# Ranks of odd and even quads in two PSUM banks, and TensorE's side work two quads at a time

## What was changed

The ranks of even quads are kept in bank 0 and of odd quads in bank 7. What was `rebase(q)` is `settle(q)`: it brings the other bank, which holds the state of the quad before last, up to the ranks that quad q + 1 starts from, by three matmuls (rest of quad q - 1, its mark off, and all of quad q) where there were two. It waits for the positions of quad q - 1. TensorE ranks two quads, then does the side work of both. VectorE makes the one-hots two quads ahead, in a ring of six. The sigmoids of the gates are written back to SBUF, since bank 7 isn't free for them; a wait on the buffer goes with that.

```diff
--- before.py
+++ after.py
@@ -39,7 +39,8 @@
 GATHERS = 15
 TABLE_LEAD = 4
 INDEX_RING = 8
-HOT_RING = 5
+HOT_RING = 6
+HOT_AHEAD = 2
 COUNT_RING = 4
 SIGNAL_QUADS = 2
 LOAD_AHEAD = 4
@@ -293,7 +294,7 @@
         iota_n = piece_ring[:, 1, :, :].rearrange("p k f -> p (k f)")[:, 0:P]
 
         bank = [ctx.enter_context(nc.psum_tensor(f"bank{i}", [P, 512], F32)) for i in range(8)]
-        ps_rank = bank[0][:, 0:SW * QUAD]
+        ps_rank = [bank[b][:, 0:SW * QUAD] for b in (0, 7)]
         ps_total = bank[1]
 
         ps_piece = [[bank[2], bank[3]] if s == 0 else [bank[2], bank[3], bank[5]] for s in range(NS)]
@@ -304,7 +305,6 @@
         ps_y = bank[6:8]
         ps_degree = [bank[look_bank[k]][:, D:D + LOC] for k in range(NW)]
         ps_look = [bank[look_bank[k]][0:NODE_P, 0:D] for k in range(NW)]
-        ps_gate = bank[7][0:NODE_P, 0:2 * D]
 
         s_src_in = sem("s_src_in")
         s_dst_in = sem("s_dst_in")
@@ -774,10 +774,10 @@
                 dve.wait_ge(s_gate, w + 1)
                 yield
                 need(m)
-                m = mark(v.tensor_tensor(row, ps_gate[:, 0:D], row, ALU.add))
+                m = mark(v.tensor_tensor(row, gate[0:NODE_P, b, 0:D], row, ALU.add))
                 yield
                 need(m)
-                v.tensor_tensor(row, ps_gate[:, D:2 * D], row, ALU.add).then_inc(s_node, 1)
+                v.tensor_tensor(row, gate[0:NODE_P, b, D:2 * D], row, ALU.add).then_inc(s_node, 1)
                 yield
 
             def node(w, parts):
@@ -821,18 +821,19 @@
 
             def hot_rows(q):
                 if q >= HOT_RING:
-                    dve.wait_ge(s_rank, q - HOT_RING + 2)
+                    dve.wait_ge(s_rank, q - HOT_RING + 3)
                 hot_tiles(hot_w[:, q % HOT_RING, :, :, :], src_w, q, SW).then_inc(s_hot_w, 1)
 
             keys(0)
             for h in range(quad0[1]):
                 totals(h)
             starts(0)
-            hot_rows(0)
+            for q in range(HOT_AHEAD):
+                hot_rows(q)
             dve.wait_ge(s_made, 4)
             for q in range(NQ):
-                if q + 1 < NQ:
-                    hot_rows(q + 1)
+                if q + HOT_AHEAD < NQ:
+                    hot_rows(q + HOT_AHEAD)
                 for what, s, i in side[q] + (after if q == NQ - 1 else []):
                     if what == "keys":
                         keys(s)
@@ -880,7 +881,7 @@
                 act.wait_ge(s_rank, q + 1)
                 if q >= 1:
                     act.wait_ge(s_index, q)
-                part = ps_rank.rearrange("p (g w t) -> p g w t", g=2, t=2)
+                part = ps_rank[q % 2].rearrange("p (g w t) -> p g w t", g=2, t=2)
                 for t in range(QUAD):
                     last = a.activation(junk[:, t, :], part[:, t // 2, :, t % 2], ACT.Relu, bias=mark_col[:, :],
                                         accum_out=pos_f[:, q % 4, t:t + 1])
@@ -944,9 +945,7 @@
                         a.activation(normed[0:NODE_P, b, :], base[0:NODE_P, order[w] % ROW_SLOTS, :], ACT.Relu, bias=shift[0:NODE_P, w:w + 1],
                                      scale=rstd[0:NODE_P, 2, w:w + 1]).then_inc(s_norm, 1)
                         act.wait_ge(s_pre, s + 1)
-                        if s >= 1:
-                            act.wait_ge(s_node, s)
-                        a.activation(ps_gate, gate[0:NODE_P, b, :], ACT.Sigmoid).then_inc(s_gate, 1)
+                        a.activation(gate[0:NODE_P, b, :], gate[0:NODE_P, b, :], ACT.Sigmoid).then_inc(s_gate, 1)
             def bias(w):
 
                 act.wait_ge(s_summed, piece0[NS - 1] + ahead + w + 1)
@@ -999,22 +998,37 @@
                 t_.matmul(ps_total[:, 0:C], ones_f[0:SW, 0:1].to_broadcast([SW, P]), step[0:SW, 0:C], start=True,
                           stop=True).then_inc(s_window_of, 1)
 
+            def hot_of(q):
+                return hot_w[:, q % HOT_RING, :, :, :].rearrange("p g w t -> p (g w t)")
+
+            def begin(s, to):
+                t_.matmul(to, ident[:, :], start_of[:, s % 2, :].rearrange("p (w g t) -> p g w t", g=2, t=2),
+                          start=True, stop=True)
+
             def rank(q):
                 s = segment_of(q)
                 if q == quad0[s]:
                     pe.wait_ge(s_starts, s + 1)
-                    t_.matmul(ps_rank, ident[:, :], start_of[:, s % 2, :].rearrange("p (w g t) -> p g w t", g=2, t=2),
-                              start=True, stop=True)
+                    if q >= 2:
+                        pe.wait_ge(s_pos, q - 1)
+                    begin(s, ps_rank[q % 2])
                 pe.wait_ge(s_hot_w, q + 1)
-                hot = hot_w[:, q % HOT_RING, :, :, :].rearrange("p g w t -> p (g w t)")
-                t_.matmul(ps_rank, before_b[:, :], hot, start=False, stop=True,
+                t_.matmul(ps_rank[q % 2], before_b[:, :], hot_of(q), start=False, stop=True,
                           skip_group_check=True).then_inc(s_rank, 1)
 
-            def rebase(q):
-                pe.wait_ge(s_pos, q + 1)
-                hot = hot_w[:, q % HOT_RING, :, :, :].rearrange("p g w t -> p (g w t)")
-                t_.matmul(ps_rank, after_b[:, :], hot, start=False, stop=False, skip_group_check=True)
-                t_.matmul(ps_rank, unmark_b[:, :], hot, start=False, stop=True, skip_group_check=True)
+            def settle(q):
+
+                s, to = segment_of(q), ps_rank[(q + 1) % 2]
+                if q + 1 == quad0[s + 1]:
+                    return
+                if q >= 1:
+                    pe.wait_ge(s_pos, q)
+                if q == quad0[s]:
+                    begin(s, to)
+                else:
+                    t_.matmul(to, after_b[:, :], hot_of(q - 1), start=False, stop=False, skip_group_check=True)
+                    t_.matmul(to, unmark_b[:, :], hot_of(q - 1), start=False, stop=False, skip_group_check=True)
+                t_.matmul(to, ones_b[:, :], hot_of(q), start=False, stop=True, skip_group_check=True)
 
             def piece(s, c):
                 n = piece0[s] + c
@@ -1076,8 +1090,7 @@
 
             for h in range(quad0[1]):
                 totals(h)
-            for q in range(NQ):
-                rank(q)
+            def side_work(q):
                 for what, k, late in side[q]:
                     if what == "look":
                         look(k, late)
@@ -1090,8 +1103,16 @@
                         count(s)
                     elif what == "piece":
                         piece(s, i)
-                rebase(q)
+
+            for q0 in range(0, NQ, 2):
+                for q in range(q0, min(q0 + 2, NQ)):
+                    if q >= 1:
+                        settle(q - 1)
+                    rank(q)
+                for q in range(q0, min(q0 + 2, NQ)):
+                    side_work(q)
             pe.wait_ge(s_z_in, NW)
+            pe.wait_ge(s_pos, NQ)
             for b in range(2):
                 last = t_.matmul(ps_y[b][0:NODE_P, 0:D], ident[:, 0:NODE_P], rows_b[:, 4, :], start=True, stop=True)
             last.then_inc(s_y_bank, 1)
```

## The program it belongs to

```python
def gnn(x, edge_index, edge_attr, voronoi_values, centralities, z_in, z_out, W_cent, b_cent, W_vor, b_vor, W_sum, b_sum):
    src, dst = edge_index[0], edge_index[1]
    in_deg = jnp.minimum(segment_sum(ones, dst, num_nodes), 511)
    out_deg = jnp.minimum(segment_sum(ones, src, num_nodes), 511)
    edge_proj = edge_attr @ W_sum + b_sum
    sum3d = segment_sum(edge_proj, src, num_nodes)
    cent_term = sigmoid(centralities @ W_cent + b_cent)
    vor_term = sigmoid(voronoi_values @ W_vor + b_vor)
    return x + z_in[in_deg] + z_out[out_deg] + cent_term + vor_term + sum3d

def reference(...):
    h = maximum(layernorm(x), 0.0)
    return x + gnn(h, ...)
```

## Baseline

| | before |
|---|---|
| median time, 3 runs | 2384.05 us (2382.47 to 2385.95) |
| profiled execution, its own time | 2383.7 us |
| its span | 2381.9 us |
| TensorE matmul busy | 1736.1 us, 73% |
| VectorE busy | 1775.8 us, 75% |
| ScalarE busy | 902.7 us, 38% |
| GpSimd busy | 1731.8 us, 73% |
| mean busy share of TensorE, 1000 to 2000 us | 78% |

### One profiled run, no edit

One profiled execution on the slowest core, in us unless ns is written; L12 is line 12 of the kernel. 1 busy time (PEld: TensorE's weight loads), 2 busy tenths in 40 slices (PEclk: granted clock), 3 DMA queues, 4 the chain that ended last, 5 costly groups with the idle time before them and its releaser, 6 DMA issues.

```text
span 2381.9 us, 43804 instructions
## 1 busy us (share of the span) xinstructions
PE 1736.1 (73%) x10099; PEld 1349.8 (57%) x10099; DVE 1775.8 (75%) x5652; ACT 902.7 (38%) x4498; POOL 1731.8 (73%) x1769
## 2 busy tenths in 40 slices
PE   5657666666667576688777777679777678769887
PEld 2235445544455454476566666567666567658666
DVE  8846677887888663389778778779876678769767
ACT  3523333444444453243433444534333324310333
POOL 5777777777777777777777777777777777760766
PEclk7857776777665688699999889789999989989988
DMA  5356544444444445598777777579777688867998
GB/s 141 107 149 195 157 128 138 128 131 133 128 134 131 135 144 162 159 276 236 222 230 217 203 214 213 168 221 271 231 217 216 193 244 260 243 200 213 246 258 217
DMA packets 487360, 453.18 MB, mean 190 GB/s; under 512 B 64739, under 2 KB 449909, under 8 KB 487100
## 3 DMA queue, kind: packets, MB, share of 16 engines
q1 hardware_dynamic: 417854, 314.06, 48.5%
q0 software_dynamic: 65952, 123.52, 15.8%
q10 hardware_dynamic: 3294, 12.80, 1.6%
HBM read 320.32 MB, written 129.73 MB: 189 GB/s over the span
## 4 chain that ended last, share of the span: by engine, by line
POOL 53%; issue 20%; DMA 13%; PE 7%; DVE 3%; ACT 3%; SPq 1%; DVEq 0%; POOLq 0%; ACTq 0%
POOL sorted L542 52%; DMA edge_ring<-in_edge_attr_dram 5%; DMA sorted<-edge_ring,pos_i 4%; PE bank L1033 3%; DMA edge_ring<-in_L_gnn_z_out_dram,out_i 3%; ACT junk L885 2%; POOL edge_ring L553 1%; DVE hot_n L695 1%; PE bank L1049 1%; DVE acc L722 1%; PE bank L1068 1%; SPq L434 0%; PE bank L979 0%; ACT bank L949 0%; PE bank L1016 0%
## 5 line engine op out<-in xcount | busy, mean ns | idle before, releaser
L542 POOL DMA_INDIRECT sorted<-edge_ring,pos_i x1660 | 1604.7, 967 | 524.8 <-issue 490.7
L1033 PE MATMUL bank<-piece_ring,hot_n 128*125 128x129 f32 x5320 | 839.5, 306 | 146.9 <-DVE hot_n L695 127.5
L1033 PEld LDWEIGHTS bank<-piece_ring,hot_n 128*125 128x125 f32 x5320 | 754.1, 208 | 265.8 <-DVE hot_n L695 222.5
L695 DVE SCALAR_TENSOR_TENSOR hot_n<-bank,wkey,piece_ring 128x250 f32<-128x250 f32 x1330 | 625.6, 471 | 304.4 <-DMA piece_ring<-sorted 270.8
L885 ACT ACTIVATE junk<-bank,mark_col 128x100 bf16<-128x100 f32 x1664 | 543.5, 337 | 182.6 <-PE bank L1010 181.4
L900 ACT ACTIVATE edge_ring<-key_f 128x5 f32<-128x5 f32 x332 | 69.7, 210 | 1069.0 <-DMA edge_ring<-in_edge_attr_dram 1062.6
L1016 PE MATMUL bank<-hot_w,after_b 128*128 128x400 bf16 x416 | 164.3, 395 | 386.3 <-ACT junk L885 386.0
L722 DVE TENSOR_TENSOR acc<-bank,acc 125x129 f32 x1330 | 376.9, 283 | 51.9 <-issue 27.9
L885 ACT ACTIVATION_READ_ACCUMULATOR junk<-bank,mark_col 128x1 f32 x1664 | 333.4, 200 | 0.0
L1016 PEld LDWEIGHTS bank<-hot_w,after_b 128*128 128x128 bf16 x416 | 44.4, 107 | 429.2 <-ACT junk L885 428.4
L1068 PE MATMUL bank<-dst_parts,hot_dh 128*125 128x256 f32 x800 | 226.6, 434 | 12.0 <-DVE hot_dh L796 11.9
(11 more groups left out here) (109 smaller groups left out, 1303.2 us busy)
## 6 DMA issues: line engine op xcount, KB each, us to landing
piece_ring<-sorted SPq DMA_DIRECT2D x1330, 130.0 KB
edge_ring<-in_edge_attr_dram SPq DMA_DIRECT2D x332, 320.0 KB, 3.8
sorted<-edge_ring,pos_i POOLq DMA_INDIRECT x1660
base<-in_x_dram SPq DMA_DIRECT2D x20, 560.0 KB
out_dram<-base ACTq DMA_DIRECT2D x19, 560.0 KB
out_dram<-base SPq DMA_DIRECT2D x9, 560.0 KB
base<-out_dram SPq DMA_DIRECT2D x9, 560.0 KB
edge_ring<-in_L_gnn_z_out_dram,out_i POOLq DMA_INDIRECT x100, 7.4
```

Of the source, the lines that this page charges most:

```text
L542: g.indirect_dma_start(rows, bass.IndirectOffsetOnAxis(index, 0), edge_ring[:, slot, at, :], None).then_inc(s_scatter[slot], 16)
L695: v.scalar_tensor_tensor(out=hot_n[:, n % HOT_SLOTS, 0:G, :], in0=iota_ps.unsqueeze(1).to_broadcast([P, G, LOC]), scalar=wkey[:, s % 2, c: ...
L1033: last = t_.matmul(to, hot_n[:, n % HOT_SLOTS, k, :], piece_ring[:, n % PIECE_SLOTS, k, 0:SUM], start=(k == 0), stop=(k == ROW_GROUPS[s] - 1))
```

## On the chip

About level: a run takes 0.32% more time than it did.

| | before | after |
|---|---|---|
| median time, 10 runs each | 2384.11 us (2382.46 to 2387.3) | 2392.59 us (2389.04 to 2395.19) |
| ratio, 95% interval | | 1.0032 [1.0022, 1.0042] |
| span of the profiled execution | 2381.9 us | 2387.8 us |

The change made the kernel slower: by 8.5 us at the medians, with a ratio of 1.0032 clear of 1. The profiled execution of after is one of the faster ones; its span is 5.9 us above that of before.

What follows compares the result with a forecast made beforehand. The prediction took GpSimd's scatters to bound the kernel and summed 2384 - 0 + 0, perhaps a microsecond or two less from steadier supply. It expected 2383 us, range 2372 to 2394.

Steps and rivals of the forecast that it cites:

- GpSimd bounds the kernel where the change acts: Before the last scatter starts: scatters 1604.7 us and idle time 524.8 us make 2129.5 of 2133.0 us.
- None of it lies on GpSimd's path: 0 us there: TensorE's loop: dropping the wait for a quad's own positions and adding a matmul changes GpSimd's path by 0 us.
- One more bf16 matmul a quad, about 161 us of TensorE: TensorE's rank loop: about 415 x 0.389 us more work, which fits because TensorE is 73% busy.
- The gates in SBUF change 100 ScalarE writes and 200 VectorE adds, off the path too: Gate work on ScalarE and VectorE: moving it to SBUF was taken to lie off GpSimd's path.
- The forecast way to slower: TensorE leaves more last pieces after the last scatter, or GpSimd waits at segment changes: 15 us, 2398 us; slower 0.22.
- some 248 us: After the last scatter: the last segment's chain of pieces, from 2138.4 us on, with its code the same.
- The range: Whole kernel: 2372 to 2394 us around an expected 2383 us; within 0.2% had chance 0.53.
- 386.3 us of TensorE: Idle time before the rebase matmuls: called real, but with the loop held back by GpSimd, not the other way round.

Runs made afterwards that it cites:

- gates alone: The kernel before with sigmoids written back to SBUF, so the 200 gate adds read two SBUF tensors: 2391.68 us against 2383.04, ratio 1.0042.
- rank part alone: The whole change, but the 200 gate adds read a constant 1.0 from PSUM in place of the gates: 2383.83 us against 2383.04 before, ratio 1.0003.

## Looking back

### Why the prediction was wrong

**The main cause.** The gates in SBUF make the 200 gate adds on VectorE read two SBUF tensors, and a scatter on GpSimd that starts while such an instruction runs takes longer. GpSimd's scatters are the critical path from 22 to 2138 us, so each lengthening of one goes straight into the time: they were busy 1604.7 us before and 1609.5 us after, and the last one started 4.8 us later. With only the gates moved to SBUF the kernel was 8.6 us slower (ratio 1.0042 [1.0029, 1.0055]), as much as with the whole change (8.5 us); with the whole change but a PSUM constant in place of the gates as the adds' input the ratio was 1.0003 [0.9994, 1.0011].

**How the price arises.** Three timelines show the two sides. They are of the whole change and of two kernels made to test it: one is the whole change with three more waits per node window between its VectorE instructions, the other the kernel before with 300 more adds (results unused, 125x256 f32, two SBUF inputs), three in a row without waits. First, the whole change with L780, the second gate add:

```profile
510.29 0.49 DVE L780 TENSOR_TENSOR base<-gate_normed,base 125x256 f32<-125x256 f32 x1
...
510.32 0.95 POOL L542 DMA_INDIRECT sorted<-edge_ring,pos_i  x1 [0.30 <-issue]
```

The add begins 0.03 us ahead of the scatter. The scatter has its usual 0.95 us, and the add takes 0.49 instead of 0.42. Next, the change with waits between the instructions, where L783 is the second gate add:

```profile
623.67 0.42 DVE L783 TENSOR_TENSOR base<-gate_normed,base 125x256 f32<-125x256 f32 x1
...
623.80 1.13 POOL L542 DMA_INDIRECT sorted<-edge_ring,pos_i  x1 [0.30 <-issue]
```

Here the add began 0.13 us ahead and ends 0.29 us after the scatter's start, and the scatter takes 0.17 us more. And the kernel with three more adds without waits, of which one is under way at the scatter's start:

```profile
616.52 1.10 DVE L781 TENSOR_TENSOR gate_normed<-rows_b 125x256 f32<-125x256 f32 x3
616.90 1.22 POOL L542 DMA_INDIRECT sorted<-edge_ring,pos_i  x1 [0.30 <-issue]
```

The row merges three adds. The second is the one under way at the scatter's start; it ends 0.39 us after that start, and the scatter takes 0.26 us over 0.96.

Counted over the whole traces, for the instructions of the gates and the layer norm and for the added ones: where one with two SBUF inputs began more than 0.07 us ahead of a scatter and ended more than 0.13 us after its start, the scatter took 0.958 us plus that end less 0.124 us. This holds within 0.02 us for 57 of 59 such scatters before, 70 of 76 after, and 86 of 86 in the kernel before with 400 more adds of two SBUF inputs, each behind a wait. Where an instruction with one input in PSUM and one in SBUF lay over a scatter's start in the same way, 622 times in the kernel before, no scatter took over 0.978 us. That is the direct comparison in one trace, beside the two kernels above.

The other side shows where a VectorE add with two SBUF inputs began between 0.07 us ahead of a scatter and 0.04 us behind its start. In the kernel with 400 adds behind waits 49 of 55 such adds ended between 0.450 and 0.462 us after the scatter's start; with one input in PSUM, 64 of 68 adds that began there ended before 0.450 us. An add takes 0.42 us, so it was held until about 0.03 us after the scatter's start (an estimate from these two numbers), and no longer: of the adds with two SBUF inputs that began 0.04 to 0.5 us after a scatter's start, 97 in the trace of after, none took over 0.44 us. In this window the scatter mostly wasn't longer, but it could be when a second such instruction, right ahead of the first, was still running: in the trace of after at 12 of 29 instructions that began in the window behind another (the gate arguments counted too), against none of 36 that began there alone. The scatter at 561.75 is of this kind, for L761 runs until 561.82. What decides between the 12 and the other 17 is open.

So whichever side has begun holds the other off. The Trainium skill, SBUF — State Buffer, section "SBUF: two separate sides", states that VectorE and GpSimd share a port pair as an exclusive lock, which a VectorE instruction with two SBUF inputs takes against a GpSimd instruction that reads SBUF. The trace agrees in the exclusion; that GpSimd holds it for its whole instruction is not what these rows show, since adds that began 0.04 us after a scatter's start ran at their usual length inside its 0.958 us.

Two SBUF inputs are not the only form that does this. Early in the kernel, while the keys are made, casts and `tensor_scalar` instructions of 829 or 832 columns with a single input in SBUF lengthened scatters too: the `tensor_scalar` at L612 lengthened two scatters of the kernel before by 0.38 us each. Over the eight traces 27 of 27 scatters over whose start such a cast or `tensor_scalar` (828 to 832 columns) lay, from over 0.07 us ahead to over 0.15 us behind, followed the same formula within 0.02 us (counted above 0.962 us in the kernel with 300 more adds, where that is the median), while none of 125 scatters with a `bn_stats` of 256 columns over its start did.

**Why the price per instruction varied.** By the formula above, an instruction costs only if a scatter starts while it runs, more than 0.12 us before its end. Scatters start every 1.26 us. Each of the following figures is the time above 0.958 us of all 1660 scatters, and behind it the part in scatters that had an instruction of the second column running 0.12 us after their start.

| kernel | instructions with two SBUF inputs | above 0.958 us | of it with one running |
|---|---|---|---|
| before | 300 | 14.4 us | 9.9 us |
| whole change | 500 | 19.2 us | 12.9 us |
| gates alone | 500 | 20.3 us | 15.1 us |
| rank part alone | 300 | 15.4 us | 10.5 us |
| whole change, waits between | 500 | 21.6 us | 15.8 us |
| before and 400 adds behind waits | 700 | 14.8 us | 10.2 us |
| before and 400 adds with an input in PSUM | 300 | 13.5 us | 8.1 us |
| before and 300 adds without waits | 600 | 30.4 us | 22.0 us |

(The second column takes the gate arguments L761, the layer-norm add L773, the gate adds and the added ones; the instructions of the keys and of the starts of segments are left out, and 4.0 to 5.5 us of the excess lies before 400 us in every kernel.)

Of the 16.0 us of the last row against the first, 12.1 us thus stand beside a running instruction, 40 ns for each of the 300 adds. Of the 400 adds behind waits, 33 lay over a scatter's start and 43 began just at one (0.07 us ahead to 0.04 behind); spread evenly over the 1.26 us it would be about 71 and 35 (an estimate from the 0.425 us of an add and these bounds). They cost little partly because few lay over a start, and partly by chance elsewhere: the scatters under the 200 gate arguments (L761) had 6.7 us of excess before and 3.7 us in that kernel, which hides some 3 us. The adds' place in time isn't a result of their being held: the 400 adds with an input in PSUM, which hold nothing up and aren't held, stood at the same places, 23 over a start and 45 just at one. What in the order of VectorE's work sets it stays open; no run shifted it by itself.

**The steps of the prediction.**

- That GpSimd bounds the kernel where the change acts: right. It is busy or in its own gap from the first to the last scatter in both kernels, 524.8 us of gaps and waits in each.
- "None of it lies on GpSimd's path: 0 us there", said of TensorE's part: right. With the gate adds reading a PSUM constant and the rest of the change kept, the ratio was 1.0003 [0.9994, 1.0011]; the waits for positions were 29.0 us with 19.0 us of it the start, against 29.3 and 18.9.
- One more bf16 matmul a quad, about 161 us of TensorE: the matmuls measured 159.4 us, but TensorE's busy time rose by only 59.6 us (1736.1 to 1795.7). Other groups' matmuls got shorter, the 800 of the `z_in` look-up from 434 to 414 ns; the granted clock averaged 0.69 of full speed from 320 to 700 us before and 0.72 after. How much of the difference is the clock and how much overlap wasn't separated. It had no effect on the time.
- "The gates in SBUF change 100 ScalarE writes and 200 VectorE adds, off the path too": this step failed. It priced the 200 adds at nothing for the bounding engine. With both inputs in SBUF they lengthen GpSimd's scatters, by 4.8 us in the profiled execution of the whole change, and moving the gates to SBUF alone cost 8.6 us at the medians. The mean of a scatter on the page before, 967 ns, stood above the 958 ns that is their median, 14.4 us over the 1660; that 9.9 us of them lay in scatters with a gate argument or a layer-norm add running could be read from the trace before.
- The forecast way to slower, that TensorE leaves more of the last pieces for after the last scatter (2398 us): it came out slower, but not in this way. From the last scatter to the end it was 248.9 us before and 250.0 after. (The "some 248 us" of the forecast counts from the last scatter at 2133.0; from 2138.4 us on it is 243.5.)
- The range reached to 2394 us, so the measured 2392.59 us lies inside it. That is luck: its upper end stood for a backlog of TensorE that didn't come.

What stays open: 2 to 3 us of the 8.5. The profiled execution shows 4.8 us in the scatters and 1.1 us behind them; the medians differ by more, and one profile each cannot tell where the rest lies.

### What to carry to other kernels

Where GpSimd issues indirect DMAs on the critical path, an operand's place on VectorE is a cost on that path: leave one input of a two-tensor instruction in PSUM, and count as on the path all instructions with two SBUF inputs, and long casts and `tensor_scalar` instructions from SBUF to SBUF. Their price can't be had from their number alone; it depends on how many lie over a scatter's start. If a group of GpSimd instructions has a mean above its median, look in the timeline at what VectorE runs at the start of the long ones, before calling VectorE's work free. An idle time that is long (386.3 us of TensorE here) is worth nothing where the engine behind it is held back by another one; cut it only when the bounding engine waits for it.

### What the runs showed of the hardware that was not expected

- An instruction on VectorE with two f32 SBUF inputs that runs while a scatter starts lengthens it: the scatter then takes (end of the instruction after the scatter's start) + 0.834 us instead of 0.958, up to 1.23 us in the rows shown here.
- The other way round an add that begins just at the scatter's start ends 0.456 us after it, and 0.42 us became 0.49. An add that begins 0.04 us later or more isn't held, though the scatter goes on to 0.958 us.
- With one of the inputs in PSUM nothing of this is seen: 400 more such adds gave 1603.8 us of scatters, against 1604.7 without them, and none of 622 scatters with such an instruction over their start was longer in the kernel before.
- Casts and `tensor_scalar` instructions of 828 to 832 columns with their one input in SBUF did the same as two inputs in SBUF, in 27 of 27 cases; `bn_stats` of 256 columns did it in none of 125.
- By the difference in scatter time alone, one added instruction with two SBUF inputs cost from 3 ns (400 adds, each behind a wait) to 53 ns (300 adds without waits; 40 ns by the scatters beside a running one), by its place in time against the scatters.
